# A perceiver layer on one core: identity-by-ones matmuls during the first loads, and nine repeated Wo matmuls at the turn to the linear attention

**Profiler page.** One profiled execution on the slowest core, in us unless ns is written; L12 is line 12 of the kernel. 1 busy time (PEld: TensorE's weight loads), 2 busy tenths in 40 slices (PEclk: granted clock), 3 DMA queues, 4 the chain that ended last, 5 costly groups with the idle time before them and its releaser, 6 DMA issues. The chain is left out here.

```text
span 2042.0 us, 26815 instructions
## 1 busy us (share of the span) xinstructions
PE 1979.8 (97%) x9676; PEld 1517.7 (74%) x9676; DVE 1237.8 (61%) x1308; ACT 991.4 (49%) x1077; POOL 742.2 (36%) x329
## 2 busy tenths in 40 slices
PE   8999999889999999999999999998999999999998
PEld 6888888766666666666666666545889999999876
DVE  4322221257777767777777787786746666666555
ACT  4111111156666656666666666653534444545442
POOL 0000000027877777877677786661000000000200
PEclk9999999999999999999999999999999999999999
DMA  7334312400011100211012200014735444444462
GB/s 288 124 124 146 120 62 103 170 34 21 27 67 68 49 27 27 95 55 41 21 47 93 67 9 6 0 57 170 282 125 187 178 178 179 177 180 179 155 231 72
DMA packets 63002, 216.67 MB, mean 106 GB/s; under 512 B 5376, under 2 KB 23296, under 8 KB 55488
## 3 DMA queue, kind: packets, MB, share of 16 engines
q1 hardware_dynamic: 62912, 215.54, 29.6%
HBM read 179.34 MB, written 36.18 MB: 106 GB/s over the span
## 5 line engine op out<-in xcount | busy, mean ns | idle before, releaser
L688 POOL TENSOR_TENSOR xa_sums<-xa_sums,stage 128x1024 f32<-128x1024 f32 x150 | 362.1, 2414 | 80.6 <-ACT stage L632 75.8
L878 PE MATMUL xa_o_ps<-stage,xa_v 128*128 128x512 f32 x768 | 363.8, 597 | 6.9 <-ACT stage L632 6.9
L746 DVE TENSOR_TENSOR xa_peak<-xa_s_ps,xa_peak 128x1024 f32<-128x1024 f32 x224 | 274.2, 1224 | 140.7 <-PE xa_s_ps L113 139.9
L111 PE MATMUL xa_s_ps<-xa_qT_hi,split 128*128 128x512 f32 x544 | 312.4, 574 | 10.1 <-ACT xa_rows L608 4.6
L608 ACT ACTIVATE xa_rows<-xa_s_ps 128x1024 f32<-128x1024 f32 x208 | 213.3, 1026 | 144.6 <-DVE xa_peak L746 114.7
L765 DVE TENSOR_TENSOR xa_rows<-xa_rows,xa_r_ps 128x1024 f32<-128x1024 f32 x208 | 248.4, 1195 | 0.0
L878 PEld LDWEIGHTS xa_o_ps<-stage,xa_v 128*128 128x128 f32 x768 | 144.5, 190 | 130.0 <-issue 110.6
L113 PE MATMUL xa_s_ps<-xa_qT_hi,split 128*128 128x512 f32 x544 | 214.8, 395 | 0.0
L112 PE MATMUL xa_s_ps<-xa_qT_lo,split 128*128 128x512 f32 x544 | 212.4, 391 | 0.0
L688 POOL TENSOR_TENSOR xa_sums<-xa_sums,xa_probs 128x1024 f32<-128x1024 f32 x75 | 179.0, 2386 | 28.1 <-ACT xa_probs L632 24.2
L632 ACT ACTIVATE stage<-xa_rows 128x1024 f32<-128x1024 f32 x144 | 152.2, 1057 | 68.3 <-DVE xa_rows L765 66.4
(11 more groups left out here) (296 smaller groups left out, 4548.9 us busy)
## 6 DMA issues: line engine op xcount, KB each, us to landing
pair_raw<-in_w_qk SPq DMA_DIRECT2D x15, 2048.0 KB, 7.8
pair_raw<-in_w_gv SPq DMA_DIRECT2D x15, 2048.0 KB, 7.7
full<-in_wo SPq DMA_DIRECT2D x16, 1024.0 KB, 5.1
pair_raw<-in_w_out SPq DMA_DIRECT2D x16, 1024.0 KB, 5.0
xa_w_raw<-in_wq SPq DMA_DIRECT2D x15, 1024.0 KB, 5.4
full<-in_ctxT SPq DMA_DIRECT2D x7, 2048.0 KB, 8.4
kT_hi_scratch<-kv_k_hi SPq DMA_DIRECT2D x32, 256.0 KB, 2.1
kT_lo_scratch<-kv_k_lo SPq DMA_DIRECT2D x32, 256.0 KB, 2.1
```

What stands on the lines that cost most here:

```text
L111: pe.matmul(out, w_hi, m_hi, start=first, stop=False)
L688: pool.tensor_tensor(sums[:, :, :], sums[:, :, :], probs[j % KEEP], ALU.add).then_inc(added, 1)
L746: dve.tensor_tensor(peak[:, :, :], s_ps[:, 2 * b:2 * b + 2, :], peak[:, :, :], ALU.max).then_inc(peak_done, 1)
L878: last = pe.matmul(o_ps[:, :], v[:, at], probs[j % KEEP][:, t, :], start=j == 0 and t == 0, stop=j == J - 1 and t == 1)
```

**Timings so far.**

- time, median of 3 runs: 2048.74 us (2046.92 to 2051.0)
- profiled execution, its own time: 2043.84 us
- span of the profiled execution: 2042.0 us, mean granted TensorE clock 0.992
- TensorE matmuls busy: 1979.8 us (97%), 9676 matmuls
- VectorE busy: 1237.8 us (61%)
- ScalarE busy: 991.4 us (49%)
- GpSimd busy: 742.2 us (36%)
- DMA: 216.67 MB, mean 106 GB/s

**Reference program.**

```python
def reference(x, ctx_4096, Wq, Wk, Wv, Wo, qkv_w, out_w, gate_w, norm_w, A, B, Wr):
    x = x + xattn(layernorm(x), ctx_4096, Wq, Wk, Wv, Wo)
    x = x + attn(layernorm(x), qkv_w, out_w, gate_w, norm_w)
    x = x + ffn(layernorm(x), A, B, Wr)
    return x

def xattn(latents, context, Wq, Wk, Wv, Wo):
    hidden_states = concatenate([context, latents], axis=1)
    q, k, v = latents @ Wq, hidden_states @ Wk, hidden_states @ Wv
    attn = softmax(einsum('bqhgd,bkhd->bhgqk', q, k) * scale)
    return einsum('bhgqk,bkhd->bqhgd', attn, v) @ Wo

def attn(hidden_states, qkv_w, out_w, gate_w, norm_w):
    q, k, v = silu(hidden_states @ qkv_w.T)
    # per block of 64: intra = ((q k^T) * decay) v, inter = (q * q_decay) kv, kv carried on
    gate = sigmoid(hidden_states @ gate_w.T)
    return gate * (norm_w * rms(intra + inter)) @ out_w.T
```

**Modification.** Twelve matmuls of `ones` (128x128, fp32, stationary) by `ident` (128x128, fp32, moving) are put at the head of TensorE's work in the first stage; they write a part of `v_ps` that is written anew later. At the end of `project_out`, where `norm is None`, which is the Wo stage alone, nine further matmuls of the kind that `keep_clock` already makes there (128x512, fp32r) follow the last transposes; they write `y_ps`, whose content has been used by then.

```diff
--- before.py
+++ after.py
@@ -195,7 +195,7 @@
                               f32(self.hT_hi[:, 2 * b:2 * b + 2, :]), ALU.subtract).then_inc(self.lo_ready, 1)
 
 
-def project_keys_values(nc, x, ctxT, wk, wv, wq, x_sb, hT_hi, hT_lo, ident, k_drams, v_dram, shared):
+def project_keys_values(nc, x, ctxT, wk, wv, wq, x_sb, hT_hi, hT_lo, ident, ones, k_drams, v_dram, shared):
 
 
 
@@ -410,6 +410,7 @@
         @block.tensor
         def _(pe):
 
+            keep_clock(pe, v_ps[:, 0, 0:P], ones[:, :], ident[:, :], 12)
             for k in range(KT):
                 pe.wait_ge(c0_lo_ready, k + 1)
                 pe.wait_ge(w_lo_ready, k + 1)
@@ -1133,6 +1134,8 @@
             for t, count in zip(range(QT), (8, 10)):
                 keep_clock(pe, y_ps[:, 0, 0, :], proj.s_hi[1][:, 0, 0:P], proj.w_hi[1][:, 0, 0:BANK], count)
                 ln.pe_turn(pe, t)
+            if norm is None:
+                keep_clock(pe, y_ps[:, 0, 0, :], proj.s_hi[1][:, 0, 0:P], proj.w_hi[1][:, 0, 0:BANK], 9)
 
 
 class PairWeights:
@@ -1644,7 +1647,7 @@
             b = Alloc(nc, inner, "x_")
             hT_hi = b.sb("hT_hi", [P, KT, TOK], F32R)
             hT_lo = b.sb("hT_lo", [P, KT, TOK], F32R)
-            project_keys_values(nc, x, ctxT, wk, wv, wq, x_sb, hT_hi, hT_lo, ident, k_drams, v_dram, shared)
+            project_keys_values(nc, x, ctxT, wk, wv, wq, x_sb, hT_hi, hT_lo, ident, ones, k_drams, v_dram, shared)
             cross_attention(nc, wq, k_drams, v_dram, hT_hi, hT_lo, ident, ones, oT_dram, shared, wo_proj)
         square_sum = a.sb("square_sum", [P, 2, TOK])
         weights = PairWeights(Alloc(nc, ctx, "pair_"), w_qk, w_gv)
```

**After the run.** Change in run time: -0.25%.

| | before | after |
|---|---|---|
| time, median | 2048.81 us (22 runs, 2041.27 to 2051.1) | 2043.03 us (22 runs, 2038.35 to 2046.47) |
| ratio after to before | | 0.9975, 95% interval 0.9969 to 0.9981 |
| profiled execution, its own time and span | 2043.84 us, 2042.0 us | 2043.28 us, 2041.5 us |
| mean granted clock of the profiled execution | 0.992 | 0.990 |
| matmuls | 9676, busy 1979.8 us | 9709, busy 1986.4 us |

The change makes the kernel 0.25% faster, 5.1 us of 2048.8 (0.0025 x 2048.8; 3.9 to 6.4 us by the interval). The two profiles don't show that: their spans are 0.5 us apart. At both places the work now runs at full clock at once, but a later stage lost full clock.

The account below looks back on a forecast made before the run. TensorE was taken to bound the kernel once its inputs are there, running slower after idling. Gains of 1.2 us at the start and 1.4 us at the turn made 2.6 us, giving 2046.2 us, range 2042.8 to 2049.8 us.

Parts of the forecast that it names:

- within 0.2%: Whole kernel: a time change of no more than 0.2% either way, given a chance of 0.71.
- 1.9 us to be had: Start: nine projection matmuls up to 11.95 us, each about 0.2 us faster at full clock, 1.9 us in all.
- counted on 1.2 us: Start: about 1.2 us of the possible 1.9 us expected, as the first matmuls may still be slow.
- fills ending early: Start: twelve fills end between 5.3 and 7.5 us; if early, idle time follows and the first matmuls may be slow.
- The turn's own stretch: Behind the Wo stage's last transposes: about 15 matmuls were 0.09 us slower, so 1.4 us to be had.
- The fills end before VectorE's last subtraction: Turn: nine fills need 2.1 us, ending near 1501.3 us, before VectorE at about 1501.7 us; 0.7 us idle left.
- Nothing else moves: Behind both places: TensorE is dense, so the gains pass through to the end, 2.6 us, 3.3 us at most.

Follow-up runs that it names:

- five: Against the kernel before: twenty matmuls at the start, nine at both ends of project_out, twenty ending the cross attention, ten ending the linear attention; 0.9953, median 2036.27 us.

**Why the prediction was mostly right, and where it was not.**

The prediction was 2046.2 us with a range of 2042.8 to 2049.8 us, and within 0.2% as the likeliest outcome. Measured were 2043.03 us and 0.25% faster, with an interval of 0.19 to 0.31%. The time lies in the range, 0.2 us from its edge. The direction held. The size of the gain was 5.1 us against 2.6 us forecast, and the outcome called likeliest was just missed.

**The main cause, shown.** TensorE's first projection matmuls no longer run at half clock. They are 0.23 us apart at once, where they were 0.43 us apart up to 11.95 us. With two fills in place of twelve they stayed slow, so the gain does not come from TensorE having run anything at all. The Trainium skill, page "TensorE: Matmul & The Clock Gate", Part 1, says that the throttled state is the default and that activity releases it; the trace agrees, with full clock first recorded at 5.23 us, while the twelve run, and at 11.85 us without them. With the start's twelve alone the kernel took 2043.7 us on average, and with both places filled 2043.7 us in the same measurement, so to within the 1 us by which such means wander the timed gain is the start's. At the turn the fills do what was meant: the idle time is 0.74 us in place of 2.81 us, and 28 matmuls fit in 3 us in place of 20. But that gain was lost again in a later stage.

**The start was sized too low.** The prediction saw 1.9 us to be had and counted on 1.2 us, for fear that fills ending early would lose the clock again. They ended at 6.44 us, 1.6 us before the first projection matmul, and the clock stayed. Over 14 traces the cross attention starts 1.9 us earlier with the fills (382.60 against 384.50 us). In timed runs the start alone gave 0.9983 (3.5 us, interval 0.9974 to 0.9992), and twenty fills gave 0.9979 (4.3 us); against repeated measurements of the kernel before, it is 3.0 and 3.1 us. The 1.9 us that the prediction saw came from one execution, whose first stretch was a short one: in eight traces without the fills full clock is first recorded between 11.56 and 14.07 us. About 1 us of the timed gain is more than the traces explain, and stays open.

**The turn's own stretch was sized right, but it did not reach the end.** 1.4 us were forecast; the linear attention's dense part is 1.5 us shorter in the traces with the nine matmuls (398.82 against 400.32 us). The fills end before VectorE's last subtraction, as argued, and delay nothing. With three of them the clock fell all the same, behind 2.12 us of idle time. The whole kernel with the nine alone measured 0.9992, with an interval of 0.9984 to 1.0001: its mean of 2046.5 us can't be told from the 2046.7 us of the kernel before, measured again.

**"Nothing else moves" was wrong.** A step of the prediction said that the gains pass through to the end. The last stage, the mixture, has the same idle time of 2.81 us ahead of it, and whether it then runs at full clock depends on what the kernel did earlier. In seven traces with neither the nine at the turn nor any ahead of the mixture, it takes 17.93 to 19.37 us to the end; in all three traces with the nine at the turn and none ahead of the mixture it takes 21.66 to 21.69 us. That gives back 3.2 us (21.67 - 18.45) and is why the two profiles' spans differ by 0.5 us only. The half-clock time of an execution, 2 x span x (1 - mean granted clock), bears it out in the timed runs: 42.9 us with the turn alone, 38.0 us in repetitions of the kernel before, although the turn itself has about 3 us less. Filling the idle time ahead of the mixture as well brought it to 31.6 us and the kernel from 2046.5 to 2042.4 us.

**How earlier fills can decide on the clock 500 us later is narrowed down, not shown.** In every trace all changes of the granted clock lie on one evenly spaced grid in time, which the kernel's stages do not reset. In the four traces whose mixture kept full clock behind 2.81 us of idle time, an instant of that grid came 1.10 to 1.14 us after TensorE fell idle. In the three with the nine at the turn and none ahead of the mixture it came after 2.00 to 2.07 us, and the clock fell there, before the mixture's first matmul. Work that arrives earlier or later meets the grid elsewhere. Why the three agree so closely was not found, and no run moved the idle time on purpose.

**Why the timed gain is larger than the profiles'.** The profiled execution of before was a lucky one: 2043.84 us against a median of 2048.81 us, with a granted clock of 0.992, which is 33 us of half clock (2 x 2042.0 x 0.008), where its runs average 41 us. The kernel before loses clock in the mixture in some executions, as the trace of one of its two repetitions showed (span 2045.4 us). With the nine at the turn and none ahead of the mixture all three traces lose it, two of them traces of the changed kernel. So the give-back weighs less in the medians than in the two profiles. How large the gain is depends on what it is measured against: 5.1 us at first, 4.1 us in a second measurement (ratio 0.998), and 3.0 us in that one against repetitions of the kernel before (2046.7 - 2043.7). The prediction took the base from one profile and did not ask how many of its low-clock stretches vary.

**Some of it was luck.** Two errors worked against each other: the start gave 1.8 us or more beyond the 1.2 us counted on, and the mixture took back what the turn gained. The gain came out larger than forecast only because the first was the larger.

**What to carry to other kernels.**

Before sizing a fill of idle time on TensorE, list the idle stretches at stage changes with the granted clock behind each, in more than one profile of the same kernel. Fill all that half clock can follow: here two places gave 0.25% and five gave 0.47%, and filling the turn alone gave nothing that could be measured, because the mixture then ran at half clock. At the turn 2.12 us of idle time left was too much, and 0.74 us was not. When a gain of a few us is at stake, measure the unchanged kernel against itself first; here it wandered by 1 us.

**What the runs showed of the hardware that was not expected.**

- The half clock is not a property of the idle stretch's length alone. At the turn, one of eight traces without the nine matmuls kept full clock (granted clock 1.00 from 1503 to 1509 us). The same 2.81 or 2.82 us ahead of the mixture were followed by full clock in four traces, two of them of the kernel before, by half clock in three others without the nine, and by 24 matmuls at half clock in three traces of kernels with the nine at the turn. Where the stretch lies against the grid of clock changes goes with it: kept with an instant of the grid 0.97 to 1.14 us into the idle time, lost with it 0.02 to 0.81 us or 2.00 us and more into it, or outside.
- How long TensorE stays slow at the start differs between executions: full clock is first recorded at 11.56 to 14.07 us in eight traces whose projection begins at about 8 us. The Trainium skill, page "TensorE: Matmul & The Clock Gate", Part 1, calls the activity window free-running and the cold count run-variable; these traces agree that it varies.
- The granted clock of the profile does not tell of the first stretch. The windows of the kernel before give 1.00 from 8 to 11 us, while its matmuls there are 0.43 us apart, the spacing that goes with 0.50 in the Wo stage (1402.6 to 1407.7 us). The trace's clock records begin only at 11.85 us, and a window ahead of them reads 1.00.
- A matmul of fp32 operands (128x128 by 128x128) appears as two instructions. Twelve such matmuls took 4.36 to 5.34 us in four traces (4.47 us in the first, 0.37 us each, mostly at half clock), and twenty took 6.78 and 6.96 us in two.
